# Mamba block with two post-norms on 8 cores: gating of the first two token tiles moved around the seam between the two big products

## The edit

The order of the last two weight tiles of the first product is interleaved, so that token tile 0 of x is done with five groups before the end; the scan's units are placed closer together, so that they end earlier by 26 steps (a step is 8 matmuls). y and gate of token tile 0 are then loaded beside the last five groups, gates by GpSimd's queue into buffers of their own. The output product begins with six groups on token tile 0 alone, then the same six weight tiles on token tile 1; for that, four more weight buffers lie where token tile 3 lay. Token tile 1 is gated in the first six groups, tiles 2 and 3 in later ones. Lines of the old gating are cut here.

```diff
-    order = [(i, it) for it in range(NT) for i in range(3)] + [(i, it) for i in range(3, 80) for it in range(NT)]
+    order = [(i, it) for it in range(NT) for i in range(3)] + [(i, it) for i in range(3, 78) for it in range(NT)]
+    order += [(78, 0)] + [x for it in range(NT - 1) for x in ((78, it + 1), (79, it))] + [(79, NT - 1)]
...
-    t_unit = [t_first + 14 + (4.0 * NM - t_first - 20) / NU * u for u in range(NU)]
+    t_unit = [t_first + 14 + (4.0 * NM - t_first - 46) / NU * u for u in range(NU)]
...
+    t_gate = 4.0 * (m_of[79, 0] + 1)
+    steps += [(t_gate + 0.1 + 0.75 * ic, 1, ("gy", ic)) for ic in range(32)]
+    steps += [(t_gate + 0.2, 2, ("gg",)), (4.0 * (m_last[78] + 1), 1, ("w2",))]
...
-        for oc in range(32):
-            for tt in tts:
-                group.append((mat, oc, tt))
+        pairs = [(oc, tt) for oc in range(32) for tt in tts]
+        if not group:
+            pairs = [(oc, tt) for tt in tts for oc in range(6)] + pairs[6 * HT:]
+        group += [(mat, oc, tt) for oc, tt in pairs]
...
+    gates_at = {G: [] for G in range(NG)}
+    for n in range(32, 64):
+        gates_at[(n - 32) * 6 // 32].append(n)
+    for n in range(64, 32 * NT):
+        gates_at[6 + (n - 64) * 4 // 5].append(n)
...
+    def w2(n):
+        return wex[n - 2] if 2 <= n < 6 else wbf[n % 2]
...
     # SyncE
+        def load_y(tt, ic):
+            e.dma_start(ysl(tt, ic), rows(yn_sp, II, tt * TT, TT, ic * 128, 128), transpose=True).then_inc(
+                d_gy[tt][ic // 8], 16)
...
+            elif kind == "gy":
+                ic, = n
+                if ic == 0:
+                    for i in range(2):
+                        e.wait_ge(d_yn[i], 16 * NU // 2)
+                    e.wait_ge(p_mm, m_of[79, 0] + 1)
+                load_y(0, ic)
...
-        load_w(0)
-        for n in range(4):
-            load_gate(n)
-        load_w(1)
-        for n in range(4, 32 * HT):
-            load_gate(n)
+        for n in range(1, 6):
+            load_w(n)
         load_res(0)
         load_res(1)
+        for n in range(32):
+            load_y(1, n)
+            if n % 6 == 5:
+                load_res(n // 6 + 2)
...
     # ScalarE
         def silu_gate(n):
+            if n < 64:
+                e.wait_ge(d_gg[n // 32][n % 32 // 8], 16 * 8)
+                g = gbuf(n)
...
-        for n in range(32 * HT):
+        for n in range(32):
             silu_gate(n)
         for G, (mat, oc, tt) in enumerate(group):
+            for n in gates_at[G]:
+                silu_gate(n)
...
     # VectorE
         def gate_mul(n):
+            if n < 64:
+                e.wait_ge(d_gy[n // 32][n % 32 // 8], 16 * 8)
+                g, y = gbuf(n), ysl(n // 32, n % 32)
...
-        for n in range(32 * HT):
+        for n in range(32):
             gate_mul(n)
         for G, (mat, oc, tt) in enumerate(group):
+            for n in gates_at[G]:
+                gate_mul(n)
...
     # GpSimd
+        def load_gates(tt):
+            for ic in range(32):
...
+                e.dma_start(gbuf(tt * 32 + ic), rows(gate_sp, L, ic * 128, 128, tt * TT, TT)).then_inc(
+                    d_gg[tt][ic // 8], 16)
...
+            elif kind == "gg":
...
+                load_gates(0)
...
+        e.wait_ge(p_mm, m_of[79, 2] + 1)
+        load_gates(1)
```

More of the change, by code:

```diff
@@ L228, in build_mamba, with gbuf @@
     lr = [f32v(O_LR + 2048 * i, 512) for i in range(4)]
+    def gbuf(n):
+        return bfv(O_PH + 18432 + n * 1024, 512) if n < 32 else ysl(2, n - 32)
     gtile = [bfv(O_LR + 1024 * i, 512) for i in range(4)]
+    wex = [bfv(O_BIG + 98304 + 8192 * i, 4096) for i in range(4)]
     ytile = [bfv(O_LR + 4096 + 1024 * i, 512) for i in range(4)]
@@ L255, in build_mamba @@
     d_gt = [sem(f"d_gt{i}") for i in range(4)]
+    d_gy = [[sem(f"d_gy{i}{k}") for k in range(4)] for i in range(2)]
+    d_gg = [[sem(f"d_gg{i}{k}") for k in range(4)] for i in range(2)]
+    d_wex = [sem(f"d_wex{i}") for i in range(4)]
     d_yt = [sem(f"d_yt{i}") for i in range(4)]
@@ L380, in build_mamba, with w2_sem, w2_before @@
     NTILE = len(first)
+    def w2(n):
+        return wex[n - 2] if 2 <= n < 6 else wbf[n % 2]
+    def w2_sem(n):
+        return (d_wex[n - 2], 16) if 2 <= n < 6 else (d_w2[n % 2], 16 * (1 if n < 2 else n // 2 - 1))
+    def w2_before(n):
+        return n - 6 if n < 8 else n - 2
+    w2_at = {last_of[w2_before(n)] + 1: n for n in range(6, NTILE)}
     end_of = {(mat, tt): G for G, (mat, oc, tt) in enumerate(group) if oc == 31}
@@ L423, in sync_prog, with load_w @@
             e.dma_start(crow[i], rows(t, n, 0, 1, 0, n)).then_inc(d_row[i], 16)
+        def load_w(n):
+            mat, oc, tt = group[first[n]]
+            if n >= 6:
+                e.wait_ge(p_g, last_of[w2_before(n)] + 1)
+            e.dma_start(w2(n), rows((wo_bf, wu_bf)[mat], DM, oc * 128, 128, 0, DM)).then_inc(w2_sem(n)[0], 16)
+        def load_y(tt, ic):
+            e.dma_start(ysl(tt, ic), rows(yn_sp, II, tt * TT, TT, ic * 128, 128), transpose=True).then_inc(
+                d_gy[tt][ic // 8], 16)
         e.dma_start(nw_s, rows(nw_in, 32, 0, 128, 0, 32)).then_inc(d_nw, 16)
@@ L475, in sync_prog @@
                 e.dma_start(rows(yn_sp, II, c * 128, 128, g * 512, 512), yn[u % 2]).then_inc(d_yn[u % 2], 16)
+            elif kind == "gy":
[5 more added lines that the diff above has]
+                load_y(0, ic)
+            elif kind == "w2":
+                e.wait_ge(d_pc, 16 * 64)
+                e.wait_ge(p_mm, m_last[78] + 1)
+                load_w(0)
         e.wait_ge(GY.sem, GY.all(NU))
@@ L486, in sync_prog @@
         e.wait_ge(d_pc, 16 * 64)
[L488 to L492, removed]
         def load_gate(n):
@@ L496, in load_gate @@
             s4 = n % 4
-            if n >= 4:
+            if n >= 68:
                 e.wait_ge(v_gt, n - 3)
+            else:
+                e.wait_ge(v_gt, 32)
             e.dma_start(gtile[s4], rows(gate_sp, L, ic * 128, 128, tt * TT, TT)).then_inc(d_gt[s4], 16)
@@ L523, in sync_prog @@
         gidx = {g: G for G, g in enumerate((m, o_, t) for m, o_, t in group)}
-        load_w(0)
-        for n in range(4):
-            load_gate(n)
-        load_w(1)
-        for n in range(4, 32 * HT):
-            load_gate(n)
+        for n in range(1, 6):
+            load_w(n)
         load_res(0)
         load_res(1)
-        ngate = 32 * HT
+        for n in range(32):
+            load_y(1, n)
+            if n % 6 == 5:
+                load_res(n // 6 + 2)
+        for n in range(64, 68):
+            load_gate(n)
+        ngate = 68
         for G in range(NG):
[L534 to L537, removed]
+            if G in w2_at:
+                load_w(w2_at[G])
+            if 5 <= G < NG - 2:
                 load_res(G + 2)
-            if ngate < 32 * NT:
-                load_gate(ngate)
-                ngate += 1
+            for n in gates_at[G]:
+                if n >= 64 and ngate < 32 * NT:
+                    load_gate(ngate)
+                    ngate += 1
             if G + 1 < NG:
@@ L649, in pe_prog @@
         for G, (mat, oc, tt) in enumerate(group):
-            w = wbf[tile_of[G] % 2]
+            w = w2(tile_of[G])
             ps = PS[G % 4]
             if first[tile_of[G]] == G:
-                e.wait_ge(d_w2[tile_of[G] % 2], 16 * (tile_of[G] // 2 + 1))
+                e.wait_ge(*w2_sem(tile_of[G]))
             if G >= 4:
@@ L788, in silu_gate @@
         def silu_gate(n):
-            e.wait_ge(d_gt[n % 4], 16 * (n // 4 + 1))
-            e.activation(gtile[n % 4], gtile[n % 4], AF.Silu).then_inc(a_gt, 1)
+            if n < 64:
+                e.wait_ge(d_gg[n // 32][n % 32 // 8], 16 * 8)
+                g = gbuf(n)
+            else:
+                e.wait_ge(d_gt[n % 4], 16 * (n // 4 - 15))
+                g = gtile[n % 4]
+            e.activation(g, g, AF.Silu).then_inc(a_gt, 1)
         def deviation(mat, tt):
@@ L807, in act_prog @@
                 e.dma_start(rows((r_sp, z_sp)[mat], L, oc * 128, 128, tt * TT, TT), r).then_inc(d_rs[G % 3], 16)
-            if ngate < 32 * NT:
-                silu_gate(ngate)
-                ngate += 1
             for mat_s, tt_s in stat_at:
@@ L969, in gate_mul @@
         def gate_mul(n):
-            e.wait_ge(d_yt[n % 4], 16 * (n // 4 + 1))
+            if n < 64:
+                e.wait_ge(d_gy[n // 32][n % 32 // 8], 16 * 8)
+                g, y = gbuf(n), ysl(n // 32, n % 32)
+            else:
+                e.wait_ge(d_yt[n % 4], 16 * (n // 4 - 15))
+                g, y = gtile[n % 4], ytile[n % 4]
             e.wait_ge(a_gt, n + 1)
-            e.scalar_tensor_tensor(ysl(n // 32, n % 32), gtile[n % 4], nw_s[:, n % 32:n % 32 + 1], ytile[n % 4],
+            e.scalar_tensor_tensor(ysl(n // 32, n % 32), g, nw_s[:, n % 32:n % 32 + 1], y,
                                    ALU.mult, ALU.mult).then_inc(v_gt, 1)
@@ L1016, in dve_prog @@
                 e.tensor_tensor(acc1[tt % 2], acc1[tt % 2], r, ALU.add).then_inc(v_acc, 1)
```

(20 more changed lines are left out.)

## The computation

```python
proj = x @ in_proj_w.T                        # gate 4096 | hbc 6144 | dt 64
xBC  = silu(causal_conv4(hbc)); dt = softplus(dt + dt_bias)
y    = ssm_scan(xBC, dt, A_log) + x_part * D  # 64 heads, state 64 x 128
yn   = group_rmsnorm(y, 8 groups) * norm_weight * silu(gate)
h1   = layernorm(x + yn @ out_proj_w.T)
h2   = layernorm(h1 + h1 @ W_up.T + top1_expert_lora(h1))   # 4 experts, rank 8
```

## The kernel as it stood

| | |
|---|---|
| measured time, median | 4678.7 us |
| undisturbed runs | 4675.8 and 4678.7 us |
| the profiled execution: its time / span of its slowest core | 4665.1 / 4663.5 us |
| TensorE busy | 4399.0 us, 94% of the span |
| VectorE / GpSimd / ScalarE busy | 51% / 35% / 32% |
| share of the chain that ended last: TensorE / DMA | 90% / 5% |
| first product, line 574: matmuls, idle before them | 10240, 58.7 us (loads of x at the start) |
| output and up product, line 665: matmuls, idle before them | 8192, 97.4 us (DVE line 972) |

### Its profile

How to read it: one execution, slowest core, us unless ns; L and a number is a source line. 1 busy time by engine, 2 the same in 40 slices (tenths; PEclk the granted TensorE clock), 3 DMA queues, 4 the chain that set the end, 5 groups by cost and what they waited for, 6 DMA issues and landing times.

```text
span 4663.5 us, 72581 instructions; the slowest of 8 cores (4644.7 to 4663.5 us)
## 1 busy us (share of the span) xinstructions
PE 4399.0 (94%) x23412; PEld 2066.0 (44%) x23412; DVE 2362.8 (51%) x3515; ACT 1477.8 (32%) x2580; POOL 1654.5 (35%) x1547
## 2 busy tenths in 40 slices
PE   5999999999999999999999399999999999989994
PEld 2444454445545545455454044444444444433341
DVE  0157667666676666766664333343333333233345
ACT  0034555555545555455453311112121111100000
POOL 6023434333343334333333011124441444144453
PEclk9999999999999999999999599999999999999997
DMA  9555555655555555555432977768884767477774
GB/s 135 94 111 105 98 107 108 111 107 96 110 108 108 98 109 108 106 105 101 89 76 57 148 197 186 196 188 245 231 250 150 235 214 232 152 238 247 245 239 156
DMA packets 413166, 698.67 MB, mean 150 GB/s; under 512 B 121176, under 2 KB 264664, under 8 KB 379992
## 3 DMA queue, kind: packets, MB, share of 16 engines
q1 hardware_dynamic: 302872, 407.70, 31.9%
q0 software_dynamic: 45408, 168.87, 23.7%
q10 hardware_dynamic: 64512, 117.47, 7.1%
HBM read 667.66 MB, written 245.42 MB: 196 GB/s over the span
## 4 chain that ended last, share of the span: by engine, by line
PE 90%; DMA 5%; SPq 2%; issue 1%; DVE 1%; POOL 1%; another core or an unknown queue 0%; ACT 0%; DVEq 0%; ACTq 0%; POOLq 0%
PE PS L574 47%; PE PS L665 35%; DMA AR<-wu_bf 2%; PE PS L624 1%; PE PS L623 1%; SPq L500 1%; DMA AR<-xt 1%; DMA out_fm<-AR 1%; PE PS L660 1%; PE PS L638 1%; PE PT L613 1%; PE PS L683 1%; PE PS L644 1%; PE PS L632 1%; SPq L499 1%
## 5 line engine op out<-in xcount | busy, mean ns | idle before, releaser
L574 PE MATMUL PS<-AR 128*128 128x512 bf16 x10240 | 2263.6, 380 | 58.7 <-DMA AR<-xt 58.7
L665 PE MATMUL PS<-AR 128*128 128x512 bf16 x8192 | 1831.9, 383 | 97.4 <-DVE AR L972 97.4
L574 PEld LDWEIGHTS PS<-AR 128*128 128x128 bf16 x10240 | 997.4, 98 | 1229.0 <-issue 75.8
L665 PEld LDWEIGHTS PS<-AR 128*128 128x128 bf16 x8192 | 794.8, 98 | 1099.1 <-issue 182.1
L911 DVE SCALAR_TENSOR_TENSOR AR<-AR 128x256 f32<-128x256 bf16 x1152 | 693.3, 609 | 178.1 <-ACT AR L715 95.5
L1155 POOL TENSOR_TENSOR AR<-AR 128x512 f32<-128x512 f32 x248 | 364.6, 1470 | 1180.5 <-ACT AR L805 1180.5
L1006 DVE TENSOR_TENSOR AR<-PS,AR 128x512 f32<-128x512 f32 x256 | 176.9, 691 | 1084.4 <-PE PS L665 1084.2
L805 ACT ACTIVATE AR<-AR 128x512 f32<-128x512 f32 x256 | 161.3, 630 | 1197.6 <-DVE AR L1006 1189.5
L1130 POOL TENSOR_TENSOR AR<-AR 128x512 f32<-128x512 f32 x128 | 162.0, 1266 | 824.3 <-DVE AR L954 810.4
L849 DVE CAST AR<-PS 128x512 bf16<-128x512 f32 x320 | 219.1, 685 | 290.2 <-PE PS L574 289.5
L926 DVE TENSOR_SCALAR AR<-PS 128x512 f32<-128x512 f32 x256 | 165.0, 686 | 386.5 <-PE PS L624 386.3
(11 more groups left out here) (120 smaller groups left out, 2855.3 us busy)
## 6 DMA issues: line engine op xcount, KB each, us to landing
AR<-wu_bf SPq DMA_DIRECT2D x96, 1024.0 KB, 7.1
AR<-win_t POOLq DMA_DIRECT2D x80, 1024.0 KB, 8.5
AR<-wo_bf SPq DMA_DIRECT2D x64, 1024.0 KB, 7.2
wo_bf<-wout_t POOLq DMA_DIRECT2D x32, 1024.0 KB, 16.1
wu_bf<-wup_t POOLq DMA_DIRECT2D x32, 1024.0 KB, 16.1
AR<-xt SPq DMA_DIRECT2D x128, 256.0 KB, 7.0
r_sp<-AR ACTq DMA_DIRECT2D x128, 256.0 KB, 7.2
AR<-r_sp SPq DMA_DIRECT2D x128, 256.0 KB, 7.6
```

Source lines behind the costliest of these rows:

```text
L574: mm = e.matmul(ps[0:128, 0:TT], wtile(i)[:, dc * 128:(dc + 1) * 128], xsl(it, dc), start=(dc == 0), stop=(dc == 31))
L665: mm = e.matmul(ps[0:128, 0:TT], w[:, dc * 128:(dc + 1) * 128], ysl(tt, dc), start=(dc == 0 and mat == 0), stop=(dc == 31))
```

## Timing with the edit

The edit saved 0.8% of the run time.

Undisturbed runs took 4634.7, 4639.8 and 4646.6 us, against 4675.8 and 4678.7 us before: a ratio of 0.992, interval 0.9906 to 0.9935, some 37 us faster instead of 91. The profiled execution took 4639.8 us, its cores 4614.6 to 4638.2 us (median 4626.6, before 4652.5).

A forecast was written before the change was run, and what follows sets the result against it. TensorE was taken to bound both sides of the seam, the gating's loads the seam itself. Of 122 us lost there, 20 + 2 + 9 = 31 would remain, saving about 91: 4678.7 - 91 = 4588 us, range 4570 to 4612.

The forecast's parts named there:

- the gating at the seam: Between the two products: 134 us with two output groups done, so 120 us of TensorE lost, about 2 more for the clock.
- 31 us of loss at the seam: Loss left at the seam after the change: 20 us first group, 2 clock, 9 seventh group, out of 122 us.
- The term of 1.12 us a load: SyncE's issue of one transposing load of y: 1.12 us, so 32 for tile 0 take about 37 us.
- the loop of residual load, eviction, multiplication and batch of y: Tile 1's y loads wait behind residual loads, evictions and multiplications in turn; the seventh group, due at 2625, loses 6 to 12 us.
- the way to a slower kernel: Scan units 0.35 us closer can't follow; TensorE waits about 1 us in each of 128: 4716 us; chance of slower 0.02.
- 22 us there for the first group and the clock: Loss left at the seam: 20 us as the first output group follows VectorE's multiplications, 2 us while the clock comes back.

## Afterwards

### Why the prediction was wrong

The prediction said 4588 us (4570 to 4612), a saving of 91 us; the changed kernel took about 4640 us, a saving of 37 us (ratio 0.992, 0.9906 to 0.9935). It was right that the gating at the seam of the two products cost 120 us of TensorE's time (slowest core; 118 in the median of the cores).

**The main cause of the shortfall: SyncE's loads of y for the two gatings came late.** The sum left 31 us of loss at the seam: the multiplications by the gate were to end 77 us after the end of the first product, and seven groups of the output product with them. The multiplications ended after 116 us, and TensorE's last wait for one after 114 (medians of the cores); less seven groups of 7 us this is 65 us of loss, 34 more than predicted. VectorE stood 60 us for y in the changed kernel, 38 with y loaded without the transposition, and 4 when the weights and gates that load beside y were cut as well, the router's loads and the residual loads moved out of the way and the scan's units set farther apart.

- *The term of 1.12 us a load failed.* The prediction priced each transposing load of y at what it costs SyncE to issue one in the old gating, and carried that into a stretch where weights, gates and the router's constants move too. The 32 loads for tile 0 took 67 us instead of 37 on the slowest core (64 in the median), six of them 23.8 us beside GpSimd's gate loads. With y loaded without the transposition, dense work resumed 92 instead of 114 us after the end of the first product. Which of the neighbours slows the transposing loads was not measured.
- *The five weight loads ahead of y of tile 1 were not in the sum at all.* The change puts 5 MB in SyncE's queue just there; six loads of y behind them took 22.1 us. With y plain they took 20.0 us, and with those weights cut to an eighth 5.8 us; dense work resumed 18 us sooner. The router's small loads on GpSimd's queue are the lesser part: moved to group 20, dense work resumed 8 us sooner. The Trainium skill, page "DMA: Bandwidth & Descriptors", section "Queues, rings and completion order", says that the loads issued by one engine share one ring on each DMA engine, consumed in ring order, and that the DMA engines take turns between the rings of different issuers. The trace is in line with the first: 20.0 us against 5.8 us behind the same number of loads, of different size. No run here isolates the second.
- *The evictions in SyncE's order were seen rightly, by sign and size.* The prediction priced the loop of residual load, eviction, multiplication and batch of y at 6 to 12 us for the seventh group; with the residual loads of groups 3 to 6 given to ScalarE, and y plain, dense work resumed 7 us sooner.

**The second cause: closer units of the scan do cost TensorE time.** The prediction moved the scan's 128 units 0.35 us closer at no cost, with VectorE's spare time as the reason, and named a cost only as the way to a slower kernel. The first product ended at 2577.1 instead of 2555.7 us (medians). TensorE's waits for x at the start were 6.4 us longer in that execution; in later runs of the same first product they were 1 to 4 us longer than before. Of the other 15 us the spacing explains about 12: with the units 8.98 steps apart instead of 8.89 (a step is 8 matmuls), and y plain in both, the first product ended 12.4 us sooner, at 2556.3, and the 8 to 10 us in which transposes waited for ScalarE were gone but for 2 us or less. An average of 8.89 steps means that 14 of the 128 units follow at 8 steps instead of 9; TensorE's waits, some eleven, fall at such a unit or one or two behind it, where the convolution isn't ready. At 8.98 steps three such units are left, and hardly any wait: what counts is how many short steps there are or how close they come, and which of the two was not separated. VectorE's spare time is an average and says nothing of the length of that chain. The same run shows that the new order of the last weight tiles costs nothing: with it the first product ends where it did before.

**What held.** Where y is there in time, VectorE's pace sets the first group: 0.67 us a multiplication (0.82 predicted), 21.3 us for 32. TensorE bounds what follows. With y plain, weights and gates cut, the router's loads and the residuals out of the way and the units farther apart, seven groups were done 66 us after the end of the first product, 17 us more than their own 49 (the prediction put 22 us there for the first group and the clock), and the kernel took 4571 us, ratio 0.978. That is even under the time predicted for the change, but this kernel leaves out loads which a full one needs: it shows that these loads and the spacing took the saving, not that the saving can be had. Of the 54 us missing, some 34 were lost at the seam and 21 in the first product.

The account closes to about 6 us: 53 us gained at the seam (118 - 65) less 21 us in the first product leaves 32 us; the cores' median of the profiled executions fell by 26 us. The rest was lost behind the seam and is not explained. That the measured time fell by 37 us goes with the kernel before having taken 4665.1 us in its profiled execution, but 4675.8 and 4678.7 us in its measured runs.

### What to carry to other kernels

When work is moved so that it overlaps something else, list every load that will then stand in the same queue ahead of the one that is waited for, and price the queue as a whole: the time of one load, read in a stretch without those others, is a lower bound. Give the loads that the next stage waits for a place ahead of bulk that is needed only later, and keep loads that wait for a consumer out of their queue. (Here bulk was cut and loads were moved; putting y ahead of the bulk was not tried.) When a pipeline is squeezed, look at its short distances and how often they come, not at the mean, and compare them with the latency of the chain inside a unit, not with an engine's spare time.

### What the runs showed of the hardware

- The issue of a transposing load by SyncE took 1.1 to 1.2 us in a quiet queue and up to 9.2 us for one load beside GpSimd's 32 gate loads. Plain loads of the same bytes in 512 pieces took 0.43 us each when quiet, and were also held up: 20.0 us for six behind five weight loads of 1 MB, 5.8 us behind five of 128 KB.
- VectorE's multiplications ran at 0.67 us each in an unbroken row (10.68 us for 16), against 0.75 to 0.82 us in the old gating, where each followed a wait or came in short rows.
